# One group of maxima scores behind the third weighted sum, and GpSimd's moments and low part at other places, in a fused token-mixing, attention and feed-forward kernel

### What does this kernel compute?

```python
def _L0_attn_ref(x, Wq, bq, Wk, bk, Wv, bv, Wo, bo):   # x = layernorm(h): 16 x 288 x 256
    q = split_heads(x @ Wq + bq)                        # 16 heads of 16
    k = split_heads(x @ Wk + bk)
    v = split_heads(x @ Wv + bv)
    scores = jnp.einsum('bhqd,bhkd->bhqk', q, k) / math.sqrt(hd)
    scores = jnp.where(causal[None, None], scores, -10000.0)
    probs = jax.nn.softmax(scores, axis=-1)
    ctx = jnp.einsum('bhqk,bhkd->bhqd', probs, v)
    return ctx.transpose(0, 2, 1, 3).reshape(b, s, d) @ Wo + bo
```

### Which lines change?

Three things move. GpSimd computes the moments of the next batch before the first selection (they stood between heads 7 and 8), and the low part of the keys between heads 7 and 8 (it stood between heads 3 and 4). In TensorE's order the third weighted sum v2, with s15 ahead of it, comes before the last two groups of scores for the maxima, m10 and m11, where m10 was ahead of s15 and v2.

```diff
@@ gpsimd, step
             if next_b and next_b.n > 1:
                 put_txt(pool, next_b)
-            if next_b and next_b.n > 1 and not turn.batch(3):
+            if next_b and next_b.n > 1:
                 moments(pool, next_b)
             if not turn.batch(3):
                 if own_b and not starts(own_b):
@@
                 for h in range(NH):
-                    if h == 4 and own_b:
+                    if h == NH // 2 and own_b:
                         split_low(pool, own_b, 1)
-                    if h == NH // 2 and next_b and not starts(next_b):
-                        moments(pool, next_b)
                     if h == NH // 2 and turn.is_step(BATCH):
                         k.feed_first["moments"](pool)
                     pool.wait_ge(s["exp_done"], b.n * NH + (h + 1))
@@
-ORDER = ("s0 s1 m2 m3 s2 s3 m4 s4 m5 s5 s6 m6 s7 v0 s8 s9 s10 m7 s11 v1 m8 s12 s13 s14 m9 m10 s15 v2 m11 v3").split()
+ORDER = ("s0 s1 m2 m3 s2 s3 m4 s4 m5 s5 s6 m6 s7 v0 s8 s9 s10 m7 s11 v1 m8 s12 s13 s14 m9 s15 v2 m10 m11 v3").split()
```

### What does the profiler show before the change?

How to read it: one execution, slowest core, us unless ns; L and a number is a source line. 1 busy time by engine, 2 the same in 40 slices (tenths; PEclk the granted TensorE clock), 3 DMA queues, 4 the chain that set the end, 5 groups by cost and what they waited for, 6 DMA issues and landing times.

```text
span 786.8 us, 18112 instructions
## 1 busy us (share of the span) xinstructions
PE 716.0 (91%) x6488; PEld 590.9 (75%) x6488; DVE 603.4 (77%) x2011; ACT 407.4 (52%) x814; POOL 400.9 (51%) x696
## 2 busy tenths in 40 slices
PE   3778989976899999999999999988889999999997
PEld 2667878876767777776677777766578899899896
DVE  4989989987799898999989898987155665565553
ACT  2634553443567776666676666665633324343421
POOL 4669989986165554667755444454522202222200
PEclk9889999998999999999999999999999999999999
DMA  9511212103423333322233333220000000000001
GB/s 303 163 40 54 68 55 68 41 15 98 144 80 97 100 101 97 88 60 79 79 100 99 100 93 83 65 70 2 2 1 27 28 27 1 27 27 27 28 18 37
DMA packets 49362, 53.02 MB, mean 67 GB/s; under 512 B 5985, under 2 KB 46841, under 8 KB 49273
## 3 DMA queue, kind: packets, MB, share of 16 engines
q1 hardware_dynamic: 48697, 51.77, 22.6%
q10 hardware_dynamic: 576, 0.10, 0.1%
HBM read 17.78 MB, written 5.24 MB: 29 GB/s over the span
## 4 chain that ended last, share of the span: by engine, by line
PE 80%; DVE 10%; issue 5%; ACT 3%; POOL 1%; DMA 1%; SPq 0%; DVEq 0%; ACTq 0%
PE psum L109 16%; PE psum L110 15%; PE psum L111 15%; PE psum L768 6%; PE psum L1474 4%; PE psum L1464 3%; PE psum L1428 3%; PE psum L1463 3%; PE psum L1363 2%; PE psum L1356 2%; PE psum L1418 2%; PE psum L1478 2%; PE psum L1437 2%; DVE psum L1250 1%; PE psum L1482 1%
## 5 line engine op out<-in xcount | busy, mean ns | idle before, releaser
L1577 POOL TENSOR_SCALAR_AFFINE_SELECT prob<-prob 128x256 f32<-128x256 f32 x256 | 97.4, 407 | 56.1 <-ACT prob L1145 54.0
L1145 ACT ACTIVATE prob<-psum 128x448 f32<-128x448 f32 x256 | 118.1, 547 | 4.1 <-PE psum L1464 3.5
L1728 ACT ACTIVATE ff_g<-psum,b_gelu 128x512 f32<-128x512 f32 x72 | 49.4, 688 | 114.1 <-PE psum L111 113.0
L1250 DVE CUSTOM_DVE_ANT_0 psum<-psum,mask_m 128x256 f32<-128x256 f32 x256 | 102.6, 463 | 2.2 <-PE psum L1428 1.1
L1733 DVE TENSOR_SCALAR ff_g_hi<-ff_g 128x512 fp32r<-128x512 f32 x72 | 32.9, 457 | 87.0 <-ACT ff_g L1728 87.0
L1061 POOL TENSOR_TENSOR parts<-rest,parts 128x576 bf16<-128x576 f32 x30 | 38.5, 1282 | 97.8 <-ACT parts L1057 97.8
L109 PE MATMUL psum<-w_dn_hi,ff_g_hi 128*128 128x256 f32 x288 | 81.4, 283 | 2.6 <-DVE ff_g_lo L1735 2.6
L110 PE MATMUL psum<-w_dn_lo,ff_g_hi 128*128 128x256 f32 x288 | 81.0, 281 | 0.0
L111 PE MATMUL psum<-w_dn_hi,ff_g_lo 128*128 128x256 f32 x288 | 80.5, 280 | 0.0
L1250 DVE CUSTOM_DVE_ANT_0 psum<-psum,mask_q 128x128 f32<-128x128 f32 x256 | 67.7, 327 | 7.2 <-PE psum L1418 7.2
L1250 DVE DVE_READ_ACCUMULATOR2_ANT nmax<- 128x1 f32 x512 | 72.3, 141 | 0.0
(11 more groups left out here) (230 smaller groups left out, 2170.8 us busy)
## 6 DMA issues: line engine op xcount, KB each, us to landing
q_st<-parts SPq DMA_DIRECT2D x96, 144.0 KB, 2.6
k_st<-parts SPq DMA_DIRECT2D x96, 144.0 KB, 2.6
x_raw<-in_x SPq DMA_DIRECT2D x16, 256.0 KB, 2.7
xt_raw<-in_xt SPq DMA_DIRECT2D x16, 256.0 KB, 2.7
out_h<-ff_out SPq DMA_DIRECT2D x16, 256.0 KB, 2.4
v_rep<-v_txt_dram SPq DMA_DIRECT2D x16, 128.0 KB
fold_up<-in_w_exp SPq DMA_DIRECT2D x1, 1028.0 KB, 9.7
fold_dn<-in_w_con SPq DMA_DIRECT2D x1, 1024.0 KB, 12.3
```

The costliest lines, as they stand in the source:

```text
L1145: act.activation(prob[:, i % HSLOTS], k.psum[:, SCORE_BANKS[i % 3], 0:W_KT1 + S], ACT.Exp).then_inc(s["exp_done"], 1)
L1250: return dve.tensor_tensor_reduce(scores, scores, mask, -1.0, KEEP, ALU.add, ALU.min, out)
L1577: pool.affine_select(out=v, in_=v, compare_op=ALU.is_ge, fill=0.0, base=0, pattern=[[0, 2], [1, P]], channel_multiplier=-1).then_inc(s["se ...
L1728: act.activation(g[:, c % 2], k.psum[:, XU[b.parity][c % 2]], ACT.Gelu, bias=k.b_gelu[:, c:c + 1]).then_inc(s["g_ready"], 1)
```

### How long did it take before?

| | |
|---|---|
| median of 3 runs | 787.67 us |
| lowest and highest | 785.62 and 790.34 us |
| the profiled execution's own time | 788.81 us |
| span of the profile | 786.8 us |
| TensorE busy | 716.0 us (91%) |
| VectorE busy | 603.4 us (77%) |
| ScalarE busy | 407.4 us (52%) |
| GpSimd busy | 400.9 us (51%) |

### What was predicted before the run?

In the attention steps TensorE and VectorE run almost without a gap, and TensorE sets the end in most. Losses of 4 and 4.2 us less 0.8 us gained make 7.4 us, so 795 us, range 787 to 801.

### What happened to the run time?

The kernel now needs 1.1% more time.

| | before | after |
|---|---|---|
| median | 787.74 us | 796.76 us |
| lowest and highest | 785.62 and 790.34 us | 794.86 and 799.28 us |
| ratio (95% interval) | | 1.0112 (1.0089 to 1.0135) |
| span of the profile | 786.8 us | 796.3 us |
| TensorE busy in the profile | 716.0 us | 720.1 us |

A forecast was written before the change was run, and what follows sets the result against it.

The forecast's parts named there:

- Step 1: Ordinary attention step: m10, now behind the third weighted sum, lands at about 432.28, so VectorE idles 1.09 us before its maxima.
- Step 2: Nine ordinary attention steps: VectorE's late chain to xt_lo starts the next projections 0.3 to 0.55 us later, 4 us in all.
- Step 3: Four steps with weight pieces on GpSimd: VectorE's chain already sets the end, so all delay counts, 4 x 1.06 = 4.2 us.
- Step 4: Last two steps: no next xn to turn, so losing the fourth weighted sum's wait gains 0.4 us each.
- Step 5: GpSimd's moved moments and keys' low part: little gain alone; they keep the third sum from waiting when pulled ahead.
- The rival: VectorE's delay is absorbed downstream; the 0.34 us wait goes in all 15 steps, 5 us less, 782.6 us; faster 0.15.

### Why was the prediction right?

**The forecast.** It was 795 us, 7.4 us slower than before, range 787 to 801. Measured were 796.76 us against 787.74 us, 9.0 us slower.

**The main cause.** In the changed kernel the scores m10 stand behind the third weighted sum on TensorE. VectorE, which has taken the maxima of m9 by then, stands idle 0.98 us in nearly every full step until m10 arrives, and all that follows in its queue is late: the last maxima, the split of the maxima, xt_lo. TensorE needs the first of these to have free banks for the next xn and waits 0.63 us there in 13 steps (8.2 us in all), where it had not waited before. With this order alone and GpSimd left as it was, the kernel took 797.68 us, 1.0101 times the kernel before (1.0083 to 1.0119). With GpSimd's moves alone it took 788.51 us, 0.9985 times (0.9967 to 1.0002). With m9 moved behind the sum as well, it took 807.02 us, 1.0223 times.

**Step 1: m10's scores land 1.09 us late.** Right within 0.1 us: the gap is 0.98 us.

**Step 2: the nine ordinary steps lose 0.3 to 0.55 us each, 4 us in all.** Right in the sum, 3.8 us. Eight of the nine grew by 0.30 to 0.44 us. The first grew by 0.99 us, and there most of it is not the order's: with the order alone it grew by 0.47 us, with GpSimd's moves alone by 0.68. The wait that carries the loss is another than the one named first. The prediction followed VectorE's chain to xt_lo. In the trace after, xt_lo ended at 442.43 and its reader on TensorE began at 442.49 with no wait listed, but TensorE had lost its time before, at the turn of xn. In this step (before and after, from start to start on TensorE) it took 2.68 and 2.53 us from m9 to the fourth weighted sum, 1.09 and 1.76 us from there to the turn of xn, and 2.06 and 1.87 us from there to the turn of the maxima: 0.15 us won, 0.67 lost, 0.19 won, 0.33 us lost in all. The prediction had the wait at xn, but as an upper bound on the gain and not as the term that sets the step. Its number came out right all the same since both paths were within 0.3 us of each other; that is partly luck.

**Step 3: in the four steps in which GpSimd also splits pieces of weights, all of the delay counts, 4.2 us.** Right in the mechanism. With the order alone each grew by 1.24 to 1.26 us, 5.0 us together, so the term was a fifth too small. In the changed kernel they grew by 1.22, 2.66, 0.98 and -0.01 us, 4.9 us together, and that this is so near is luck, as two things that were not foreseen cancel. The 2.66 contains a stretch in which TensorE ran at half clock. In the last of the four GpSimd's operations met VectorE's chain otherwise: the three two-input operations of the split of the maxima took 1.41 us together, where they took 2.53 us before.

The stretches around that half clock in the kernel after (us, busy time and count of PE, PEld, DVE, ACT, POOL, then the granted clock of TensorE, DMA share, GB/s):

```profile
320.00:324.00 4.00, 2.26 (x20) 1.81 (x20) 3.83 (x10) 0.93 (x2) 3.92 (x4) 1.00 0.00 0
324.00:326.00 2.00, 2.00 (x12) 2.00 (x13) 1.97 (x10) 0.08 (x1) 0.44 (x1) 0.71 0.05 13
326.00:328.00 2.00, 2.00 (x10) 2.00 (x10) 0.74 (x4) 0.89 (x2) 0.00 (x0) 0.50 0.00 1
328.00:330.00 2.00, 2.00 (x15) 1.57 (x15) 0.47 (x2) 0.89 (x2) 0.00 (x0) 0.94 0.51 138
```

The same stretch of the kernel with the order alone:

```profile
320.00:324.00 4.00, 2.24 (x19) 1.80 (x19) 3.83 (x9) 0.80 (x2) 3.25 (x4) 1.00 0.00 0
324.00:326.00 2.00, 1.95 (x14) 1.95 (x15) 1.98 (x8) 0.25 (x2) 0.00 (x0) 1.00 0.04 10
```

The clock fell to 0.50 (1.2 GHz) behind four microseconds in which TensorE was busy for 2.26. With the order alone TensorE was busy for 2.24 us of the same four, and the clock did not fall. That step is 25.71 us long in the kernel after and 24.30 us with the order alone, so the fall cost about 1.4 us, an estimate, as GpSimd's order differs between the two as well. Only one such fall lies inside the 15 steps, and with the order alone there is none; there the loss is as large, so the clock is not the cause. It may still be a part of the 9.0 us: the four runs of the changed kernel took 794.86 and 795.50 us at mean granted clocks of 0.978 and 0.980, and 798.02 and 799.28 us at 0.976 and 0.974. Whether the longer waits made such falls more likely stays open.

**Step 4: the last two steps gain 0.4 us each.** Wrong: they lost 0.4 us together. Two things were mis-stated. First, the fourth weighted sum waits for ScalarE's copy of the third out of their one bank, and this order does not shorten that: the two sums start 1.73 us apart before and 1.76 us apart after. What the order gains is that m10 fits into this gap, less what s15, now straight behind m9, waits for an exponential (0.26 us): the last step became 0.19 us shorter, and not 0.4. Second, in the step before last the third weighted sum already waited 0.20 us for selections before the change. It waits 0.40 us with the order alone (that step then takes 0.14 us longer), 0.57 us with GpSimd's moves alone (0.60 us longer) and 0.75 us with both (0.54 us longer). There GpSimd now has the keys' low part and the feed-forward's first moments one behind the other between heads 7 and 8, 1.28 and 1.7 us, and the selection of head 8 starts only behind them, at 526.25 (timeline of the changed kernel, GpSimd and TensorE):

```profile
526.25 2.94 POOL L1575 TENSOR_SCALAR_AFFINE_SELECT prob<-prob 128x256 f32<-128x256 f32 x8
527.80 0.69 PE L1474 MATMUL psum<-prob,v_aug 128*32 128x288 f32 x8 [0.75 <-POOL prob L1575]
```

The prediction did not look at what else stands at head 8. This miss of 1.2 us and the 0.7 us by which the steps with weight pieces lost more than foreseen are what its sum was short of.

**Step 5: GpSimd's moves bring little alone, and keep the third sum from waiting when it is pulled ahead.** Right: alone 0.9985 times, not told apart from 1. Without them the ordinary steps grew by 0.45 to 0.49 us, with them eight of the nine by 0.30 to 0.44, as the third sum then starts 0.30 us behind s15 and not 0.44. The moments fitted ahead of the first selection, for whose exponential GpSimd still waits 0.24 us in an ordinary step of the changed kernel. One effect was not foreseen. The load of v_rep stands behind the keys' low part in the queue that issues the transfers, so it came later, and GpSimd waited for it in 14 steps, 11.9 us in all and 1.3 us at most. No wait of TensorE or VectorE for it is listed; it did move GpSimd's later operations against VectorE's chain.

**The rival** was that the delay would be absorbed and only the 0.34 us wait before the fourth sum go, which would have given 782.6 us. The listed wait did go, but it brought the fourth sum forward by only 0.15 us in an ordinary step, and TensorE lost 0.67 us between it and the turn of xn.

### What carries over to other kernels?

When two engines feed each other in a ring with a few tenths of a microsecond of slack, putting a producer behind a long group to remove one wait is worth what the consumer's queue can spare. Read the consumer's row: if it starts that piece of work with no gap behind the one before, each tenth of delay goes into its chain. And ask which buffers the delayed work holds: here a longer wait appeared at the operation that reuses the banks. Before you count a listed wait as a gain, look at what else the waiting operation needs: the view named GpSimd's selections, but the copy on ScalarE ended later, and it stayed where it was relative to the sum before it. Before work is moved to another place in a loop, look at the first and last steps for what already stands there.

### What did the runs show of the hardware?

With GpSimd's moves alone, a VectorE operation of 128x16 elements with two SBUF inputs (L1279) took 1.10 us where a GpSimd operation of 1.27 us, which reads two inputs from SBUF, had begun 0.21 us ahead of it; it ended at 410.59, and the GpSimd operation at 410.55. With GpSimd idle the same operation took 0.18 us (at 531.63 in the changed kernel). So the trace shows it held until the other was done. A conversion of the same chain, which has one input (L1288), took its usual 0.20 us at 346.51 in the kernel with TensorE's order alone, beside a GpSimd operation that ran from 346.38 to 347.64. These traces agree with the Trainium skill, page "SBUF — State Buffer", section "SBUF: two separate sides", which says that VectorE and GpSimd share a port pair as an exclusive lock, that a VectorE operation takes part in a two-port mode, or with two SBUF inputs against a GpSimd operation that reads SBUF, and that the second to start is blocked for the whole instruction of the first.

Such holding moves time between steps when GpSimd's order changes: with GpSimd's moves alone the ordinary steps became up to 0.3 us longer (the first one 0.7 us) and the steps with weight pieces 0.6 to 1.0 us shorter, and no difference in the whole could be told.
